# Evictions ahead of exponentials, reciprocals behind bias products, first projections in the transposes' banks, and one values projection moved to the cross half

## The chip, the cores and the metric

The kernel runs on one core of one Trainium2 chip. The metric is the time of one execution in microseconds of the device. The core has five engines that run on their own queues, each in order: TensorE (PE, matrix products), VectorE (DVE), ScalarE (ACT), GpSimd (POOL) and SyncE (SP), which here only starts transfers. They hand work to each other through semaphores.

## The reference

The kernel computes one decoder layer with the norms behind the residuals, in fp32, on 8 batches of 256 tokens of width 256:

```
x = layernorm(x + attn(x))            # 16 heads of 64, one shared k and v, l2-normed q and k, mask, 2 null keys
x = layernorm(x + xattn(x, ctx, box)) # 16 heads of 64, own k and v per head; scores get log(max(g, 1e-6)),
                                      # g = relu(sin/cos features of box distances @ Wg + bg)
x = layernorm(x + ffn(x))             # 8 trees of depth 7: silu(x W_in + b) on the nodes of the visited paths, @ W_out
```

In the second attention the kernel multiplies exp(scores) by the clipped g, which is what adding the logarithm in front of the softmax does.

## The kernel before, in words

After a setup the function `body` runs once per batch on every engine (eight times), and then a stage for the trees runs over all tokens. The order on each engine is written out by hand; nothing schedules it. A body has two halves of eleven steps (`STEPS = CH + 3`). The 16 heads go in 8 pairs. In step s of either half TensorE makes the scores of pair s, the transposes of the probabilities of pair s-2 and the products with the values of pair s-3. Pairs 0 to 7 are the first attention (the self half), pairs 8 to 15 the second (the cross half). For one pair the chain is:

- TensorE: `scores1` or `scores2` into two banks of `psS` (two pairs alternate).
- VectorE: the row maxima (`largest`, L881 and L882, or L983), and in the self half `biases` (L887), a product of the negated maxima with the query norms `q_r`.
- ScalarE: four exponentials into `ee` (L1286 or L1320); `ee` has room for three pairs.
- VectorE: in the cross half the product with g and its sums (L974); in both the reciprocal `rec` (L912, L978).
- GpSimd: `share` (L1445), the product of `ee` with `rec`.
- TensorE: `transposes` (L500) into the two banks of `psT`, one pair at a time; ScalarE and VectorE copy them out (`take_probs`, L1248, L899) to `pt`.
- TensorE: `values` (L518) into bank 0 of `psO`; VectorE or ScalarE copies the result to `o_t` (L919, L1347).

Between these steps stand pieces of other work, which the text calls fillers. On TensorE in the self half they are the projections of the cross half's keys (`project` with `xwk`, uses XK, copied out by ScalarE to `kx`, L1258) and values (`cross_values`, uses XV, to `v2`, L1272); then the output product `first_out`, and `relational`, which makes g from the box features. In the cross half they are the cross queries (XQ), and for the next batch `kv`, `tokens_t`, `queries` (QRY) and `keys_t` (KT). VectorE's fillers in the self half prepare the features of this batch (`scaled`, L820, and `whole_turns`, L827 and L828), and ScalarE turns them into sines; `geometry` and ScalarE's `distances` start the next batch's.

The banks that fillers go through are a table, `USES`: for each use in the order of the program, which engine takes it out and which bank it has. Before the change nearly every filler that ScalarE takes out has the one bank called SPARE (bank 4, `psO` bank 1), so each waits until ScalarE has taken the one before it (`use`, L354 to L359). Banks 5 and 6 are the two of `psT`. In the self half ScalarE's queue has, in each step, the exponentials first, then `take_probs`, then the filler's eviction:

```
for s in range(STEPS):                     # L1276, cut
    if s < CH:  ... four ACT.Exp ...       # L1286
    if 2 <= s < CH + 2:  take_probs(s - 2, 3 * P)
    if s < 4:  keys(s)
    elif s < CH:  cross_values(s - 4)
```

Of the kernel before, what the change touches and what calls it, by code (L numbers as in the profile page):

```python
# [29 lines left out]
CH = E // P  # L30
# [29 lines left out]
def decoder(nc, a):  # L60

    with ExitStack() as ctx:
# [100 lines left out]
        def own(lo, n):  # L163
# [44 lines left out]
        USES = ([("a", 5)] + [("a", SPARE)] * 7  # L208
# [3 lines left out]
                + [("a", SPARE)] + [("v", 5), ("v", 6)] + [("a", SPARE)] * 2  # L212
                + [("a", 5)] + [("a", SPARE)] * 5 + [("a", 0)]
# [3 lines left out]
        XK, XV = (0, 1, 2, 3), (4, 5, 6, 7)  # L217
        REL = (8, 11, 14, 16, 18, 21, 24, 27)
        PNT, OUT1, X1T = 10, 13, 20
        XQ = (23, 26, 29, 30)  # L220
        KV, XNT, KT, SS, SST, OUT2 = 31, 32, 34, 38, 39, 40
        QRY = (33, 35, 36, 37)
# [50 lines left out]
        def _(sp):  # L273
# [41 lines left out]
            def load_next(b):  # L315
# [35 lines left out]
        def _(pe):  # L351
# [71 lines left out]
            def scores1(b, p):  # L423

                if p == 0:
                    pe.wait_ge(s_ring_v, taken(b - 1, SST))
                if p >= 2:
                    pe.wait_ge(s_exp, b * 4 * NPAIR + 4 * (p - 1))
# [16 lines left out]
            def body(b, last):  # L445
# [35 lines left out]
                def transposes(p, first):  # L481
                    i = first + p
                    pe.wait_ge(s_pn, b * NPAIR + i + 1)
                    if i == 0:
                        pe.wait_ge(s_ring_a, taken(b, XK[0]))
# [57 lines left out]
                for s in range(STEPS):  # L543
                    if 1 <= s < CH:
                        scores1(b, s)
                    if s == 1 and b >= 1:
# [3 lines left out]
                    elif s < CH:  # L550
                        cross_values(s - 4)
                    if s == CH:
                        use(b, OUT1)
                        for c in range(3):
# [43 lines left out]
                def scores2(p):  # L598
# [6 lines left out]
                    if p == 4:  # L605
                        pe.wait_ge(s_ring_a, taken(b, XQ[3]))
# [13 lines left out]
                for s in range(STEPS):  # L620
                    if s < CH:
                        scores2(s)
                    if s == 0:
                        project(b, XQ[2], xwq, 2, xc_t)
                    if s == 2:
                        project(b, XQ[3], xwq, 3, xc_t)
                    if not last:
                        if s == 2:
                            kv(b)
                        if s == 3:  # L630
                            tokens_t(b)
                        if s == 4:
                            queries(b, 0)
                        if s == 6:
                            keys_t(b)
# [973 lines left out]
```

## Time and profile before

| | us |
|---|---|
| median of three runs (lowest to highest) | 1413.78 (1410.35 to 1415.51) |
| the profiled execution, its own time | 1413.15 |
| its span, from the first to the last instruction | 1411.4 |
| TensorE busy (share of the span) | 1180.5 (84%) |
| VectorE busy | 838.9 (59%) |
| ScalarE busy | 657.6 (47%) |
| GpSimd busy | 349.4 (25%) |
| mean granted TensorE clock | 0.929 of full speed |

TensorE's busy time includes stretches at the lower clock, so it is more than its work at full speed. The sections below take the second batch (body 1) for all readings; its first exponential starts at 349.29 us and that of the third batch at 487.63 us.

### The profile page before, as it was taken

The page shows a single profiled execution, that of the slowest core. Times are in us where ns is not written, and L with a number is a line of the kernel's source. Part 1 is how long each engine was busy: PE and PEld are TensorE (multiplying, and loading weights), DVE is VectorE, ACT ScalarE, POOL GpSimd, SP SyncE. Part 2 cuts the span into 40 slices and gives each one's busy share as a digit, 9 for nine tenths or more (in the row PEclk, how much of TensorE's full clock was granted, in tenths as well). Part 3 has the DMA queues.
Part 4 walks back from the last instruction along what each step waited for, and adds up shares of the span by engine and source line. Part 5 has one row for each costly group of instructions (what it writes and reads, how often), then busy time and mean ns, then how long its engine had stood idle before and what let it go on. Part 6 is the DMA issues. An engine that isn't in the chain of part 4 may idle for free.

```text
span 1411.4 us, 19395 instructions
## 1 busy us (share of the span) xinstructions
PE 1180.5 (84%) x7089; PEld 828.1 (59%) x7105; DVE 838.9 (59%) x1948; ACT 657.6 (47%) x1535; POOL 349.4 (25%) x443
## 2 busy tenths in 40 slices
PE   4279887979796979788968887888888879999997
PEld 3146664756474657565746565656655656666665
DVE  4767647774766576556765675576566643334343
ACT  2454655556555654564556545554555342211211
POOL 0631333133303330343033313331332130000000
PEclk9689998999998999899989998999899999999999
DMA  6110000010000001000100010000000300000000
GB/s 233 36 46 16 26 9 1 16 34 1 1 21 29 1 8 30 13 0 9 34 8 1 8 34 9 1 8 26 1 1 1 124 1 0 1 15 15 1 16 15
DMA packets 14776, 30.04 MB, mean 21 GB/s; under 512 B 4762, under 2 KB 8602, under 8 KB 13082
## 3 DMA queue, kind: packets, MB, share of 16 engines
q1 hardware_dynamic: 14682, 28.80, 6.5%
q8 instruction: 57, 0.93, 0.3%
q14 instruction: 37, 0.30, 0.1%
HBM read 25.03 MB, written 3.77 MB: 20 GB/s over the span
## 4 chain that ended last, share of the span: by engine, by line
PE 55%; DVE 19%; ACT 12%; issue 7%; POOL 5%; SPq 1%; DMA 1%; another core or an unknown queue 0%; POOLq 0%; DVEq 0%; ACTq 0%
PE psO L367 8%; PE psO L534 8%; PE psT L500 6%; PE psS L713 6%; PE psO L738 6%; PE psO L518 5%; ACT ee L1286 5%; ACT ee L1320 4%; DVE ee L974 4%; POOL q_r L1422 4%; DVE nmx L983 3%; PE psS L468 3%; PE psO L527 3%; DVE sbias L887 3%; PE psT L468 2%
## 5 line engine op out<-in xcount | busy, mean ns | idle before, releaser
L1445 POOL TENSOR_TENSOR ee<-ee,rec 128x512 f32<-128x512 f32 (+1 forms) x256 | 236.9, 936 | 223.8 <-DVE rec L978 223.8
L1286 ACT ACTIVATE ee<-psS,sbias,q_r 128x130 f32<-128x130 f32 (+1 forms) x256 | 127.7, 509 | 141.6 <-DVE sbias L887 141.6
L500 PE MATMUL psT<-ident,ee 128*128 128x128 f32 x896 | 139.3, 303 | 53.9 <-issue 48.8
L899 DVE COPY pt<-psT 128x384 f32<-128x384 f32 (+1 forms) x96 | 57.7, 601 | 211.3 <-PE psT L500 210.0
L500 PEld LDWEIGHTS psT<-ident,ee 128*128 128x128 f32 x896 | 123.0, 160 | 89.9 <-issue 81.3
L1320 ACT ACTIVATE ee<-psS,nmx 128x256 f32<-128x256 f32 x256 | 100.3, 475 | 119.6 <-DVE nmx L983 119.6
L518 PE MATMUL psO<-pt,v 128*64 128x256 f32 (+1 forms) x1024 | 127.7, 371 | 0.4 <-ACT pt L1248 0.4
L1401 ACT ACTIVATE g<-psS,inb 128x512 f32<-128x512 f32 x64 | 44.0, 687 | 169.4 <-DVE g L1139 157.6
L713 PE MATMUL psS<-g,w_a 128*128 128x512 f32 x256 | 118.2, 605 | 0.9 <-ACT g L1391 0.9
L738 PE MATMUL psO<-w_b,g 128*128 128x256 f32 x512 | 115.6, 379 | 0.0
L974 DVE CUSTOM_DVE_ANT_0 ee<-ee,g 128x256 f32<-128x256 f32 x256 | 93.5, 422 | 32.8 <-ACT ee L1320 32.8
L738 PEld LDWEIGHTS psO<-w_b,g 128*128 128x128 f32 x512 | 97.3, 190 | 16.0
L1248 ACT ACTIVATE pt<-psT 128x384 f32<-128x384 f32 (+2 forms) x128 | 83.8, 655 | 44.5 <-PE psT L500 44.3
L527 PE MATMUL psO<-xwv,inb 128*128 128x512 f32 x128 | 68.3, 659 | 32.7 <-ACT kx L1258 23.8
L367 PE MATMUL psO<-xc_t,w_a 128*128 128x256 f32 x192 | 62.8, 484 | 35.5 <-ACT kb L1233 29.1
L518 PEld LDWEIGHTS psO<-pt,v 128*64 128x64 f32 x1024 | 63.3, 139 | 44.4 <-issue 25.6
L1139 DVE TENSOR_SCALAR g<-psS,inb 128x512 bf16<-128x512 f32 x32 | 24.0, 751 | 107.3 <-PE psS L713 107.3
L367 PE MATMUL psO<-inb,xwk 128*128 128x256 f32 x192 | 61.1, 473 | 31.2 <-ACT kx L1258 30.5
L1445 POOL TENSOR_TENSOR pn<-ee,rec 128x4 f32<-128x4 f32 x128 | 25.8, 202 | 228.2 <-DVE rec L912 228.2
L534 PE MATMUL psO<-w_a,o_t 128*128 128x256 f32 x256 | 66.7, 400 | 17.0 <-ACT v L1272 17.0
L612 PE MATMUL psS<-kx,q_t 64*128 64x256 f32 x512 | 77.2, 423 | 2.9 <-ACT ee L1320 2.9
L713 PEld LDWEIGHTS psS<-g,w_a 128*128 128x128 f32 x256 | 49.4, 195 | 50.2 <-issue 48.7
(182 smaller groups left out, 2137.4 us busy)
## 6 DMA issues: line engine op xcount, KB each, us to landing
w_b<-lr_d SPq DMA_DIRECT2D x24, 192.0 KB
inb<-in_x SPq DMA_DIRECT2D x8, 256.0 KB, 2.6
inb<-in_x_t SPq DMA_DIRECT2D x8, 256.0 KB, 2.7
inb<-in_box_i SPq DMA_DIRECT2D x8, 256.0 KB, 3.5
inb<-in_ctx_t SPq DMA_DIRECT2D x8, 256.0 KB, 2.6
w_a<-in_w_in SPq DMA_DIRECT2D x1, 2048.0 KB, 8.7
w_b<-in_w SPq DMA_DIRECT2D x1, 2048.0 KB, 8.3
out<-g SPq DMA_DIRECT2D x16, 128.0 KB, 1.8
```

The source lines that it names most:

```text
L367: mm = nc.tensor.matmul(o[:, cc * S:(cc + 1) * S], w[:, k, c * P:(c + 1) * P], src[:, k, :], start=(k == 0), stop=(k == KD - 1))
L500: mm = nc.tensor.transpose(psT[:, hh, lo:lo + P], src, ident[:, :])
L518: mm = nc.tensor.matmul(o, lhs, rhs, start=(j == 0), stop=(j == NT - 1))
L527: mm = nc.tensor.matmul(o, ctx_t[:, k, t * P:(t + 1) * P], xwv[:, k, n * 512:(n + 1) * 512], start=(k == 0), stop=(k == KD - 1))
L534: mm = nc.tensor.matmul(o[:, t * D:(t + 1) * D], o_t[:, c, t * P:(t + 1) * P], w[:, c, :], start=(c == 0 and t == 0), stop=(c == CH - 1 an ...
L713: mm = nc.tensor.matmul(psS[:, 2 * (u % 2) + c, :], w_in[:, k, w * P:(w + 1) * P], x_cols[n % 2][:, k, :], start=(k == 0), stop=(k == KD - 1))
L738: mm = nc.tensor.matmul(o, m_t[u % 2][:, c, t * P:(t + 1) * P], w_2[:, 2 * tree + c, :], start=first, stop=final)
L974: steps.append(nc.vector.tensor_tensor_reduce(e, e, g[:, t, 2 * (s - 1) + hh, :], 1.0, 0.0, ALU.mult, ALU.add, psum_e[:, i, 2 * t + hh:2 * ...
L1248: nc.scalar.activation(pt[:, i % 2, 0:halves, 0:n], psT[:, 0:halves, 0:n], ACT.Copy).then_inc(s_pta, 1)
L1286: nc.scalar.activation(ee[:, s % 3, t, hh, 0:n], psS[:, 2 * (s % 2) + hh, lo:lo + n], ACT.Exp, bias=sbias[:, s, j:j + 1], scale=q_r[:, t, ...
L1320: nc.scalar.activation(ee[:, i % 3, t, hh, NULLS:NULLS + S], psS[:, 2 * (i % 2) + hh, t * S:(t + 1) * S], ACT.Exp, bias=nmx[:, i, j:j + 1] ...
L1445: return nc.gpsimd.tensor_tensor(dst, ee[:, i % 3, t, :, lo:lo + n], rec[:, i, 2 * t:2 * t + 2].unsqueeze(2).broadcast_to([P, 2, n]), ALU. ...
```

## The change

No operation is added or dropped. Operations change their place in the queues, and fillers their banks:

- ScalarE, self half: the eviction of a filler stands ahead of the exponentials of its step (from step 1 on); the sines of parts 2 and 3 come one step later. Cross half: the evictions of `cross_values(3)`, `kv`, `tokens_t` and `queries` stand ahead of the exponentials, `keys_t` behind the last `queries`; `distances` is moved from the time of the relational products to behind the cross queries and to steps 3 and 5.
- VectorE, self half: `maxima` of pair s stands ahead of the reciprocal of pair s-1, and the feature pieces are spread one per step, their last ones and the norm of the batch before (`x2`) into the last three steps; `geometry` goes behind the statistics of `x1`, and the eviction of relational product 2 behind that norm.
- TensorE: the key projection of step 1 gets the second bank of `psT`; the values projections run in the order 0, 2, 1, and the fourth moves from step 7 of the self half to step 2 of the cross half; the first output product moves from step 8 to step 7. The fourth cross query is a step earlier and in a bank of `psT`, where `kv` was; `kv`, `tokens_t` and `queries(0)` are a step later; `keys_t` goes to step 8, in a bank of `psS`.
- SyncE: the load of the next `x` goes ahead of that of the next context, which now waits for the fourth values projection in the cross half, and the separable factors come behind it.
- Setup: the same order for its `queries` and `keys_t`.

The core of the diff:

```
-        USES = ([("a", 5)] + [("a", SPARE)] * 7
+        USES = ([("a", 5), ("a", 6)] + [("a", SPARE)] * 5
...
-        XK, XV = (0, 1, 2, 3), (4, 5, 6, 7)
+        XK, XV = (0, 1, 2, 3), (4, 6, 5, 30)
...
 # SyncE, load_next
+                sp.wait_ge(s_ring_v, taken(b, OUT1))
+                sp.dma_start(x_in, a["x"][b + 1]).then_inc(s_x, 16)
                 sp.wait_ge(s_ring, through(b, XV[3]))
                 sp.dma_start(ctx_t, a["ctx_t"][b + 1]).then_inc(s_ctx, 16)
-                sp.wait_ge(s_ring_v, taken(b, OUT1))
-                sp.dma_start(x_in, a["x"][b + 1]).then_inc(s_x, 16)
 # TensorE, transposes
                     if i == CH:
                         pe.wait_ge(s_ring_v, taken(b, REL[7] + 1))
-                        if not last:
-                            pe.wait_ge(s_ring_a, taken(b, KV))
+                        pe.wait_ge(s_ring_a, taken(b, XQ[3]))
 # TensorE, self half
-                    elif s < CH:
-                        cross_values(s - 4)
+                    elif s < CH - 1:
+                        cross_values((0, 2, 1)[s - 4])
+                    if s == CH - 1:
+                        use(b, OUT1)
+                        first_out(0)
 # TensorE, cross half
+                    if s == 1:
+                        project(b, XQ[3], xwq, 3, xc_t)
                     if s == 2:
-                        project(b, XQ[3], xwq, 3, xc_t)
+                        cross_values(3)
                     if not last:
-                        if s == 2:
+                        if s == 3:
                             kv(b)
...
                         if s == 6:
-                            keys_t(b)
                             queries(b, 1)
...
                         if s == CH:
                             pe.wait_ge(s_exp, b * 4 * NPAIR + 4 * (NPAIR - 1))
                             queries(b, 3)
+                            keys_t(b)
 # VectorE, self half
+                    if 1 <= s < CH:
+                        maxima(b, s, then)
                     if 1 <= s <= CH:
                         dve.wait_ge(s_exp, b * 4 * NPAIR + 4 * s)
                         nc.vector.reciprocal(rec[:, s - 1, :], psum_e[:, s - 1, :]).then_inc(s_rec, 1)
-                    if 1 <= s < CH:
-                        maxima(b, s, then)
...
-                relational(2, 0)
+                if last:
+                    relational(2, 0)
+                else:
+                    geometry(b, then)
                 dve.wait_ge(s_rstd, powers(b, LN1_POW))
                 normalise([x1[:, t, :] for t in range(NT)], x1).then_inc(s_x1, 1)
+                if not last:
+                    relational(2, 0)
 # ScalarE, self half
                 for s in range(STEPS):
+                    if 1 <= s < 4:
+                        keys(s)
+                    elif 4 <= s < CH - 1:
+                        cross_values((0, 2, 1)[s - 4])
                     if s < CH:
                         act.wait_ge(s_bias, b * NPAIR + s + 1)
...
 # ScalarE, cross half
                 for s in range(STEPS):
                     i = CH + s
+                    if s == 2:
+                        cross_values(3)
+                    if not last:
+                        if s == 3:
+                            kv(b)
+                        if s == 4:
+                            tokens_t(b)
+                        if s >= 5 and s < CH:
+                            act.wait_ge(s_rec, b * NPAIR + CH + min(s - 4, 3))
+                            queries(b, s - 5)
                     if s < CH:
                         act.wait_ge(s_bias, b * NPAIR + i + 1)
...
                     if not last:
+                        if s == 3:
+                            distances(b, 2)
+                        if s == 5:
+                            distances(b, 3)
```

How the queues stand before and after, at three places. Lines are those of each kernel's own file (the changed one is up to five lines longer at these places). First ScalarE in the self half, at the step of pair 3, where `kx` is the eviction of a key projection, `ee` the exponentials and `pt` the copy of transposed probabilities. Before:

```order
L1286 ACTIVATE ee,psum_e<-psS,sbias,q_r 128x130 [waits s_tr,s_bias]
L1286 ACTIVATE ee,psum_e<-psS,sbias,q_r 128x130
L1286 ACTIVATE ee,psum_e<-psS,sbias,q_r 128x258 x2
L1248 ACTIVATE pt<-psT 128x384 [waits s_tr]
L1258 ACTIVATE kx<-psO,vec 128x256 [waits s_ring]
L1258 ACTIVATE kx<-psO,vec 128x256
```

After:

```order
L1259 ACTIVATE kx<-psO,vec 128x256 [waits s_ring]
L1259 ACTIVATE kx<-psO,vec 128x256
L1291 ACTIVATE ee,psum_e<-psS,sbias,q_r 128x130 [waits s_tr,s_bias]
L1291 ACTIVATE ee,psum_e<-psS,sbias,q_r 128x130
L1291 ACTIVATE ee,psum_e<-psS,sbias,q_r 128x258 x2
L1249 ACTIVATE pt<-psT 128x384 [waits s_tr]
```

The two evictions move from the end of the step to its start, in front of the exponentials that they used to follow.

Second, VectorE in the self half at a step with a scaling of features: `rec` is the reciprocal of the pair before, `nmx` and `sbias` the maxima and bias products of this pair, `feat` and `xn` the feature pieces. Before:

```order
L912 RECIPROCAL rec<-psum_e 128x4 [waits s_exp]
L881 TENSOR_REDUCE nmx<-psS 128x2 [waits s_sc]
L882 TENSOR_REDUCE nmx<-psS 128x2
L887 TENSOR_TENSOR sbias<-nmx,q_r 128x4 [waits s_v]
L899 COPY pt<-psT 128x384 [waits s_pv,s_tr]
L919 COPY o_t<-psO 128x256 [waits s_pv]
L820 SCALAR_TENSOR_TENSOR feat<-feat,fconst,kl_i 128x1024 [waits s_fln]
```

After:

```order
L884 TENSOR_REDUCE nmx<-psS 128x2 [waits s_sc]
L885 TENSOR_REDUCE nmx<-psS 128x2
L890 TENSOR_TENSOR sbias<-nmx,q_r 128x4 [waits s_v]
L917 RECIPROCAL rec<-psum_e 128x4 [waits s_exp]
L902 COPY pt<-psT 128x384 [waits s_pv,s_tr]
L922 COPY o_t<-psO 128x256 [waits s_pv]
L823 SCALAR_TENSOR_TENSOR feat<-feat,fconst,kl_i 128x1024 [waits s_fln]
```

The reciprocal, which releases GpSimd, moves from ahead of the reductions to behind the bias product.

Third, TensorE in steps 1 and 2 of the cross half: `L612` (after: `L614`) are the scores, `xwq` a cross query projection, `wkv` the next batch's `kv`, `xwv` the values projection, `L500` the first transposes of this half. Before:

```order
L612 MATMUL psS<-kx,q_t 128x256 x4
L612 MATMUL psS<-kx,q_t 128x256 [waits s_exp,s_ring_a]
L612 MATMUL psS<-kx,q_t 128x256 x3
L367 MATMUL psO<-xc_t,xwq 128x256 [waits s_ring_a]
L367 MATMUL psO<-xc_t,xwq 128x256 x3
L378 MATMUL psT<-wkv,inb 128x128 [waits s_ring_v,s_xt]
L378 MATMUL psT<-wkv,inb 128x128 x3
L500 MATMUL psT<-ident,ee 128x128 [waits s_pta,s_ring_a,s_ptv,s_ring_v,s_pn]
```

After:

```order
L614 MATMUL psS<-kx,q_t 128x256 x4
L367 MATMUL psT<-xc_t,xwq 128x256 [waits s_ring_v]
L367 MATMUL psT<-xc_t,xwq 128x256 x3
L614 MATMUL psS<-kx,q_t 128x256 [waits s_exp,s_ring_a]
L614 MATMUL psS<-kx,q_t 128x256 x3
L527 MATMUL psO<-xwv,inb 128x512 [waits s_ring_a]
L527 MATMUL psO<-xwv,inb 128x512
L500 MATMUL psT<-ident,ee 128x128 [waits s_pta,s_ring_a,s_ptv,s_ring_v,s_pn]
```

The query projection comes ahead of the third scores and no longer waits for ScalarE; the transposes' wait on `s_ring_a`, before for the eviction of `kv`, is now for that of this query projection; a values projection fills the place in front of them.

## Rows read from the trace of the kernel before

**Rows 1.** The page: busy time of the engines; shares of the chain by engine.

```profile
PE 1180.5 (84%) x7089; PEld 828.1 (59%) x7105; DVE 838.9 (59%) x1948; ACT 657.6 (47%) x1535; POOL 349.4 (25%) x443
...
PE 55%; DVE 19%; ACT 12%; issue 7%; POOL 5%; SPq 1%; DMA 1%; another core or an unknown queue 0%; POOLq 0%; DVEq 0%; ACTq 0%
```

**Rows 2.** Busy time by stretch, second batch: length, PE, PEld, DVE, ACT, POOL, clock, DMA.

```profile
349.29:391.89 42.60, 32.03 (x190) 19.98 (x188) 31.27 (x58) 24.05 (x82) 14.28 (x31) 0.92 0.02 7
391.89:421.42 29.53, 29.53 (x255) 23.25 (x257) 19.55 (x42) 13.91 (x25) 2.18 (x4) 1.00 0.03 10
421.42:465.75 44.33, 32.72 (x192) 23.78 (x189) 28.82 (x91) 23.02 (x54) 15.08 (x16) 0.85 0.10 28
465.75:487.63 21.88, 21.88 (x150) 16.06 (x149) 10.57 (x26) 14.49 (x23) 9.29 (x5) 1.00 0.00 1
```

**Rows 3.** Timeline, self half, TensorE: start, us, operation, idle before it and releaser.

```profile
356.50 3.43 PE L367 MATMUL psO<-inb,xwk 128*128 128x256 f32 x8 [3.81 <-ACT kx L1258]
...
360.76 0.93 PE L438 MATMUL psS<-kb,q_t 64*128 64x130 f32 x8
...
362.14 1.99 PE L367 MATMUL psO<-inb,xwk 128*128 128x256 f32 x8
...
363.98 0.82 PE L500 MATMUL psT<-ident,ee 128*128 128x128 f32 x6
...
364.72 0.87 PE L518 MATMUL psO<-pt,v 128*64 128x256 f32 x8
...
365.52 0.93 PE L438 MATMUL psS<-kb,q_t 64*128 64x130 f32 x8
```

**Rows 4.** Timeline, self half, the other engines.

```profile
349.09 0.16 DVE L887 TENSOR_TENSOR sbias<-nmx,q_r 128x4 f32<-128x4 f32 x1 [0.57 <-POOL q_r L1422]
...
351.41 0.18 DVE L912 RECIPROCAL rec<-psum_e 128x4 f32<-128x4 f32 x1 [2.15 <-ACT ee L1286]
...
352.54 1.06 DVE L887 TENSOR_TENSOR sbias<-nmx,q_r 128x4 f32<-128x4 f32 x1
352.54 1.04 POOL L1445 TENSOR_TENSOR ee<-ee,rec 128x512 f32<-128x512 f32 x1
...
353.63 0.46 ACT L1286 ACTIVATE ee<-psS,sbias,q_r 128x130 f32<-128x130 f32 x1 [1.53 <-DVE sbias L887]
...
355.61 0.84 ACT L1258 ACTIVATE kx<-psO,vec 128x256 f32<-128x256 f32 x2
...
360.87 0.49 ACT L1248 ACTIVATE pt<-psT 128x384 f32<-128x384 f32 x1
...
379.77 1.28 DVE L820 SCALAR_TENSOR_TENSOR feat<-feat,fconst,kl_i 128x1024 f32<-128x1024 f32 x1
```

**Rows 5.** Timeline: a norm of `x2`, and two rows of the relational stretch.

```profile
363.72 0.73 DVE L783 TENSOR_SCALAR x<-x,ln_m,ln_r 128x256 f32<-128x256 f32 x2
...
404.66 0.40 DVE L947 COPY pn_t<-psS 32x256 f32<-32x256 f32 x1
...
406.83 1.13 PE L577 MATMUL psO<-vw,pn_t 32*128 32x256 f32 x4
```

**Rows 6.** Timeline, cross half, ScalarE and TensorE.

```profile
424.08 1.57 ACT L1320 ACTIVATE ee<-psS,nmx 128x256 f32<-128x256 f32 x4 [1.86 <-DVE nmx L983]
...
435.40 1.75 ACT L1214 ACTIVATE feat<-c_i,ncj 128x256 f32<-128x256 f32 x4
...
435.78 1.94 PE L500 MATMUL psT<-ident,ee 128*128 128x128 f32 x8 [6.03 <-issue]
...
441.19 1.57 ACT L1320 ACTIVATE ee<-psS,nmx 128x256 f32<-128x256 f32 x4 [2.83 <-DVE nmx L983]
...
443.46 1.06 ACT L1248 ACTIVATE pt<-psT 128x1024 f32<-128x1024 f32 x1
...
445.61 1.57 ACT L1320 ACTIVATE ee<-psS,nmx 128x256 f32<-128x256 f32 x4 [1.09 <-DVE nmx L983]
...
456.54 3.75 PE L367 MATMUL psO<-xc_t,w_a 128*128 128x256 f32 x8 [3.93 <-ACT kb L1233]
```

More of the change, by code:

```diff
@@ L549, in body @@
                         project(b, XK[s], xwk, s, ctx_t)
-                    elif s < CH:
-                        cross_values(s - 4)
+                    elif s < CH - 1:
[3 more added lines that the diff above has]
+                        first_out(0)
                     if s == CH:
-                        use(b, OUT1)
-                        for c in range(3):
+                        for c in range(1, 3):
                             first_out(c)
@@ L641, in body @@
                             queries(b, 3)
+                            keys_t(b)
                     if s == CH:
-                        pe.wait_ge(s_ring_a, taken(b, XQ[3] if last else QRY[2]))
+                        pe.wait_ge(s_ring_a, taken(b, XV[3] if last else QRY[2]))
                         for c in range(3):
@@ L667, in _ @@
             pe.wait_ge(s_nk, 1)
-            queries(-1, 0)
+            for n in range(4):
+                queries(-1, n)
             keys_t(-1)
-            for n in range(1, 4):
-                queries(-1, n)
             pe.wait_ge(s_wout, 16)
@@ L929, in body @@
                             normalise([x2[:, NT * (b - 1) + t, :] for t in range(NT)], x1).then_inc(s_seq, 1)
-                    if 3 <= s < 5:
-                        whole_turns(b - 1, 1, s - 3, then)
-                    if s == 5:
-                        scaled(b - 1, 2, then)
-                    if 6 <= s < CH:
-                        whole_turns(b - 1, 2, s - 6, then)
-                    if s == CH:
-                        scaled(b - 1, 3, then)
-                        whole_turns(b - 1, 3, 0, then)
-                    if s == CH + 1:
-                        whole_turns(b - 1, 3, 1, then)
-                        if not last:
-                            geometry(b, then)
                 for half in range(2):
@@ L1297, in body @@
                         sine(1)
-                    if s == CH + 1:
+                    if s == CH + 2:
                         sine(2)
                         sine(3)
-                if not last:
-                    distances(b, 0)
-                    distances(b, 1)
                 o = bank(b, X1T)
@@ L1348, in body @@
                                              bias=bv[:, s - 3:s - 2]).then_inc(s_ota, 1)
+                    if not last and s == CH:
+                        act.wait_ge(s_rec, b * NPAIR + CH + 4)
+                        queries(b, 3)
+                        keys_t(b)
                     if 2 <= s < CH + 2:
@@ L1365, in _ @@
             log_widths(-1)
-            queries(-1, 0)
+            for n in range(4):
+                queries(-1, n)
             act.wait_ge(s_nk, 1)
             keys_t(-1)
-            for n in range(1, 4):
-                queries(-1, n)
             for n in range(3):
@@ L1463, in body @@
                     step.then_inc(s_pn, 1)
-                    if not last and i == CH + 2:
+                    if not last and i == CH + 3:
                         key_power(b)
```

78 lines of the change are left out of this document (33 added, 45 removed).

## The prediction

> **What bounds the kernel now.** I read the page first: TensorE is busy for 84% of the span and 55% of the chain is its work, while VectorE and ScalarE hold 31% of the chain although neither is busy for 60% [rows 1]. So TensorE is the bound in part of each batch, and in the rest the engines wait for each other. Which part, the table by stretch tells [rows 2]. A batch takes 138.34 us in four stretches: the steps of the self half (42.60), its output and relational products (29.53), the cross half to its last group of exponentials (44.33), and the end (21.88). In the second and fourth TensorE is busy without a gap, at a clock of 1.00. In the first it idles for 42.60 - 32.03 = 10.57 us and in the third for 11.61, with the clock at 0.92 and 0.85. All that a change of order can win lies in these two.
>
> The timelines show what ends the idle time. In the self half a key projection starts 3.81 us late, released by ScalarE's eviction of the projection before it [rows 3]: one bank serves both, and that eviction (0.84 us) stands behind the exponentials, which waited 1.53 us for the bias product [rows 4]. After the wait the projection takes 3.43 us where the next, coming without one, takes 1.99 [rows 3]: near twice, as between the clock's levels of 1.2 and 2.4 GHz. The bias product takes 1.06 us instead of 0.16, and ends with GpSimd's multiplication [rows 4]: the reciprocal releases GpSimd, and VectorE's next operation on SBUF is held until it is through. In the cross half the first transposes start after 6.03 idle us; the profile names no releaser, but in the code they wait for the eviction of `kv` from their bank, behind two more operations on ScalarE. Later `queries` wait 3.93 us for `keys_t`, and take 3.75 instead of 1.99 [rows 6].
>
> **The self half after.** Let T be the start of a step's scores on TensorE. At full clock the projection follows at T+1.38, the transposes at T+3.22, the values at T+3.96 and the next scores at T+4.76 [rows 3]. With the changed order:
>
> - ScalarE takes the projection at T+3.3 and is done at T+4.15; the exponentials (353.63 to 355.61, 1.98 [rows 4]) end at T+6.2, the copy (0.49) at T+6.7. The next step's transposes need that copy at T+7.98 and the scores of the pair after next need the exponentials at T+9.5. Spare: 1.3 and 3.3 us. The next projection finds its bank empty (T+4.15 against T+6.14).
> - VectorE's reductions and bias product end near T+3.1, before ScalarE is free at T+4.15, so they are off the path. The reciprocal follows; GpSimd ends 2.17 us after it starts (351.41 to 352.54 + 1.04 [rows 4]), at T+5.3 for the pair before. Its transposes come at T+7.98.
>
> So a step costs TensorE's 4.76. From the first exponential to the scores of pair 2 I take 2.5 (the exponentials' 1.98 and two hand-offs); step 2 has no values yet, 4.76 - 0.80 = 3.96; steps 3 to 6 are 19.04; in step 7 an output product of four matmuls (half of a projection's 1.84) replaces a projection, 3.84. Sum 29.3 against 42.60: a gain of 13.3. This is 1.8 above TensorE's warm work there, so it asks no more than that the waits go.
>
> **The relational stretch.** It loses an output product (0.92) and TensorE has no slack in it [rows 2], so every delay of VectorE shows. VectorE is busy there for 19.55 of 29.53 us and gets two pairs of `whole_turns` (each under the 1.28 of a scaling [rows 4]) and the norm of `x2` (0.73 [rows 5]): room on the whole, but not at two points. The copy of the null probabilities ends at 405.06, and its product starts at 406.83 [rows 5], a spare of 1.77; one `whole_turns` and the norm, some 1.8, now come directly ahead: I take 0.3. `geometry` delays the norm of `x1` and with it the eviction of relational product 2, whose banks product 5 needs: 0.8. Ends: nothing, or all that is put ahead (1.8 and about as much for `geometry`), 3.6. Net I take a loss of 0.2.
>
> **The cross half after.** The start is the same, exponentials 2.66 us after the scores (424.08 [rows 6]). The first transposes no longer wait for `kv` but for the fourth cross query, taken after the second exponentials; the values projection of 1.9 us fills that gap. Where nothing else delays, a step is the loop of ScalarE and VectorE, 445.61 - 441.19 = 4.42 [rows 6]: three steps, 13.3. Steps 4 and 6 have `distances` in front on ScalarE. From exponentials to the end of the wide copy it needs 443.46 + 1.06 - 441.19 = 3.33, then 1.75 for `distances` [rows 6]: 5.1; with the two-operation eviction of `queries`, 5.6. Steps 5 and 7 I take at 4.6, as a query projection fills TensorE. Sum 33.2 against 465.75 - 424.08 = 41.67: 8.5. In the end stretch TensorE is full; `keys_t` and a late copy join it: 0.4 back. Net 8.1. Ends: 10.7 if all steps keep 4.42 and the end stays; nothing if ScalarE's evictions hold each step as the old waits did.
>
> **The rest.** Of SyncE's loads `x` starts no later, and the next context, box and factors some 10 us later, for use half a batch on: nothing. Exponentials' table load: ScalarE has `distances` ahead of it until 0.2 us before the maxima arrive. This and five other places have under 0.5 us to spare; at 0 to 3.0 a batch I take 0.8. The setup waits for weights and features: nothing. The last batch has no `kv` or `queries` in its cross half, so I count no gain there. The tree stage is unchanged.
>
> **Sum.** A batch gains 13.3 - 0.2 + 8.1 - 0.8 = 20.4, seven of them 142.8; the last 13.3 - 0.2 - 0.8 = 12.3. Together 155.1. The profiled execution took 1413.15 (span 1411.4), which gives 1258.0; it is 0.6 below the median of the runs, so I leave it there. Its own range, with the ends above: 1234 (no margins lost, steps at the loop's rate) to 1292 (3.0 a batch lost, 2.0 more in the relational stretch).
>
> **Rivals.**
>
> A. *VectorE becomes the bound of the self half.* GpSimd's multiplication used to run beside reductions that read PSUM, and now runs beside copies from PSUM and the feature pieces on SBUF. Should these be held as the bias product was, VectorE's step is 1.04 (reductions) + 0.16 + 2.17 (reciprocal to GpSimd's end) + 1.28 = 4.65, against TensorE's 4.76: level. Without it, two copies much like ScalarE's 0.49 take the place of 2.0 of waiting, about 3.7. If hand-offs make the held step 5.3, six steps of eight batches lose 0.5 each: 26, 1284. For it speaks the bias product's row; against it that the pieces are last in their step, when GpSimd is nearly through. The Trainium skill (SBUF — State Buffer, Who interferes with whom) says that VectorE and GpSimd share a port pair under an exclusive lock, held for a whole instruction, that operations with two SBUF inputs and 2-port copies contend for it, and that `tensor_reduce` never does. By that rule the held step is the right one, as the bias product's 1.06 against 0.16 agrees; the forecast above would stand with no room left, and this rival has its chance.
>
> B. *Only the self half pays.* ScalarE, with `distances` inside the cross half's steps, is late for each copy, and TensorE waits as before: 7 x 8.1 = 57 less, 1315. For it: two steps already come out above 4.42. Against: ScalarE is busy for 23.02 of 44.33 there [rows 2].
>
> C. *The margins close, too,* and TensorE fills most of what idle time I left in the cross half: 1258 - 31 = 1227.
>
> D. *Slower.* Evictions ahead put ScalarE's head at the mercy of TensorE: eviction, exponentials, copy, transposes and values then follow one another, 3.22 + 0.84 + 1.98 + 0.49 + 0.74 + 0.80 = 8.07 a step. With 8.07 - 5.7 (42.60 over 7.5 steps) a step in six steps of eight batches, 114 is lost and 57 won in the cross half: 1470. It decides from 6.9 a step on. For it: the queue is in order. Against: each transposes need the copy of a pair one step older, with 1.3 spare.
>
> E. *No change:* the waits removed only uncover equal ones, 1413. TensorE's work leaves 22 us a batch, so they would have to come back wholly.
>
> **How the numbers follow.** The forecast has 0.64, A 0.13, B 0.08, C 0.05, D 0.07, E 0.03. A measurement of this kernel can tell some 0.5% from no change, 7 us; faster by more is all but D and E: 0.90; within it 0.03; slower 0.07. The range takes in the forecast's own, A and, by a little, B, and leaves C, D and E out: 1234 to 1316.
>
> **What would show it.** In the profile after: exponentials of the self half 4.7 to 4.8 us apart from pair 3 on; bias products at 0.16; no projection above 2.1 us; TensorE's idle time below 3 us in the first stretch and some 6 in the third; the first transposes of the cross half within 1 us of the values projection. Wrong would be TensorE waiting in the self half for VectorE's bias products (A), or for copies behind `distances` (B), or in the relational stretch for more than 2 us.

## The result and the profile after

The changed kernel takes 1229.03 us (median of four runs, 1226.92 to 1229.38) against 1412.16 (four runs, 1410.35 to 1415.51): a ratio of 0.870, interval 0.868 to 0.872. That is 29 us less than the 1258 forecast, and 5 below the lower end of the range. The profiled execution took 1229.38 (span 1227.6). The page's busy times and shares of the chain, against [rows 1]:

```profile
PE 1120.7 (91%) x7089; PEld 781.2 (64%) x7105; DVE 812.2 (66%) x1948; ACT 651.5 (53%) x1535; POOL 365.2 (30%) x443
...
PE 69%; DVE 11%; POOL 8%; issue 7%; ACT 2%; SPq 1%; DMA 1%; another core or an unknown queue 0%; POOLq 0%; DVEq 0%; ACTq 0%
```

TensorE's share of the chain rose from 55 to 69%; VectorE and ScalarE fell from 31 to 13. The table by stretch is of the same batch as in the rows ahead, with the columns and cuts of [rows 2]. It is the third of the eight (body 2), not the second: in the kernel before, the first exponentials of the batches start at 72.52, 211.80 and 349.29 us.

```profile
299.90:327.36 27.46, 26.89 (x189) 17.76 (x187) 24.30 (x49) 21.08 (x73) 13.04 (x26) 1.00 0.01 1
327.36:357.99 30.63, 29.11 (x252) 22.38 (x252) 24.03 (x52) 12.83 (x27) 5.60 (x9) 1.00 0.03 10
357.99:392.93 34.94, 31.90 (x208) 22.31 (x206) 27.49 (x91) 26.99 (x64) 14.70 (x16) 1.00 0.15 42
392.93:413.92 20.99, 20.47 (x141) 14.68 (x138) 10.57 (x26) 13.67 (x21) 9.58 (x5) 1.00 0.01 2
```

The batch fell from 138.34 to 114.02 us: the self half gained 15.14, the relational stretch lost 1.10, the third stretch gained 9.39 and the end 0.89. Seven times 24.32 and 14.0 in the last batch (15.14 - 1.10) are 184.3; the two profiled executions lie 183.8 apart. So close a match is in part luck: from the first exponentials of the first batch to those of the last (72.52 to 1037.81 us before, 71.92 to 869.47 after) the seven gained 167.7, 23.96 each, and the last batch with all behind it gained 15.5, where the forecast had 12.3; 0.6 lies ahead of them. TensorE's idle time in the first stretch fell from 10.57 to 0.57, and its clock is 1.00 in all four: the time of slowed matmuls went with the waits. TensorE's steps in the self half (timeline: start, us, operation), against [rows 3]:

```profile
306.12 0.93 PE L439 MATMUL psS<-kb,q_t 64*128 64x130 f32 x8
...
307.22 1.95 PE L367 MATMUL psO<-inb,xwk 128*128 128x256 f32 x8
309.00 0.82 PE L500 MATMUL psT<-ident,ee 128*128 128x128 f32 x6
309.75 0.87 PE L518 MATMUL psO<-pt,v 128*64 128x256 f32 x8
310.55 0.93 PE L439 MATMUL psS<-kb,q_t 64*128 64x130 f32 x8
```

No row has a wait, and scores follow scores after 4.43 us (four steps, 306.12 to 323.80, average 4.42) where 4.76 were forecast. Most of what is left of waiting stands in the relational stretch and the cross half (timeline; the bracket is the idle time before and its releaser):

```profile
327.95 1.28 DVE L823 SCALAR_TENSOR_TENSOR feat<-feat,fconst,kl_i 128x1024 f32<-128x1024 f32 x1
...
328.06 1.23 POOL L1445 TENSOR_TENSOR pn<-ee,rec 128x4 f32<-128x4 f32 x1
...
330.33 0.88 PE L500 MATMUL psT<-ident,ee 128*128 128x128 f32 x6 [0.97 <-POOL ee L1445]
...
349.56 0.60 PE L458 MATMUL psS<-w_b,lr_c 75*128 75x256 bf16 x4 [0.55 <-DVE g L908]
...
371.68 1.06 PE L500 MATMUL psT<-ident,ee 128*128 128x128 f32 x8 [0.86 <-issue]
...
375.76 1.05 ACT L1249 ACTIVATE pt<-psT 128x1024 f32<-128x1024 f32 x1
...
376.91 1.06 PE L500 MATMUL psT<-ident,ee 128*128 128x128 f32 x8 [1.49 <-issue]
...
393.54 1.99 PE L367 MATMUL psS<-xc_t,w_a 128*128 128x256 f32 x8
```

### The profile page after: what moved, and what is told of

It is laid out like the page before. It is cut to its first block, busy times and chain, and to the rows that moved or that the text cites. A ratio compares the mean times of both kernels' runs of the same rounds, so it can differ in the third digit from the quotient of the medians.

```text
span 1227.6 us, 19419 instructions
## 1 busy us (share of the span) xinstructions
PE 1120.7 (91%) x7089; PEld 781.2 (64%) x7105; DVE 812.2 (66%) x1948; ACT 651.5 (53%) x1535; POOL 365.2 (30%) x443
## 4 chain that ended last, share of the span: by engine, by line
PE 69%; DVE 11%; POOL 8%; issue 7%; ACT 2%; SPq 1%; DMA 1%; another core or an unknown queue 0%; POOLq 0%; DVEq 0%; ACTq 0%
PE psO L367 9%; PE psO L518 8%; PE psT L500 8%; PE psS L716 7%; PE psO L741 7%; PE psO L534 6%; PE psS L614 5%; PE psO L527 5%; POOL q_r L1422 4%; PE psS L439 2%; PE psS L469 2%; POOL ee L1445 2%; DVE g L908 2%; POOL pn L1445 2%; ACT ee L1291 1%
## 5 line engine op out<-in xcount | busy, mean ns | idle before, releaser
L500 PE MATMUL psT<-ident,ee 128*128 128x128 f32 x896 | 120.6, 275 | 40.8 <-issue 30.2
L500 PEld LDWEIGHTS psT<-ident,ee 128*128 128x128 f32 x896 | 101.9, 141 | 79.1 <-issue 58.4
L741 PEld LDWEIGHTS psO<-w_b,g 128*128 128x128 f32 x512 | 97.3, 190 | 16.1
L1422 POOL TENSOR_TENSOR ln_r<-ln_v,mhalf 128x2 f32<-128x2 f32 x24 | 17.4, 726 | 229.4 <-DVE ln_v L782 229.4
L1445 POOL TENSOR_TENSOR pn<-ee,rec 128x4 f32<-128x4 f32 x128 | 41.5, 324 | 118.8 <-DVE rec L917 118.8
L984 DVE TENSOR_REDUCE nmx<-psS 128x4 f32<-128x1024 f32 x64 | 76.6, 1197 | 0.1
L1422 POOL TENSOR_TENSOR g<-g,mhalf 128x4 f32<-128x4 f32 x4 | 4.0, 1007 | 242.5 <-DVE g L1171 242.5
L614 PE MATMUL psS<-kx,q_t 64*128 64x256 f32 x512 | 72.7, 403 | 0.0
L1154 DVE SCALAR_TENSOR_TENSOR g<-psT,inb,g 128x512 f32<-128x512 f32 x64 | 45.1, 746 | 40.6 <-PE psT L728 19.9
```

What stands on the lines that cost most here:

```text
L500: mm = nc.tensor.transpose(psT[:, hh, lo:lo + P], src, ident[:, :])
L614: mm = nc.tensor.matmul(psS[:, 2 * (i % 2) + hh, t * S:(t + 1) * S], q_t[rows, p, t * P:(t + 1) * P], kx[rows, p, :], start=True, stop=True)
L741: mm = nc.tensor.matmul(o, m_t[u % 2][:, c, t * P:(t + 1) * P], w_2[:, 2 * tree + c, :], start=first, stop=final)
L984: nc.vector.tensor_reduce(nmx[:, i, :].rearrange("p (t h) -> p t h", t=NT), four, AX.X, ALU.max, negate=True).then_inc(s_bias, 1)
L1445: return nc.gpsimd.tensor_tensor(dst, ee[:, i % 3, t, :, lo:lo + n], rec[:, i, 2 * t:2 * t + 2].unsqueeze(2).broadcast_to([P, 2, n]), ALU. ...
```

## The experiments

Times are medians; each stands against the changed kernel's 1229.03, and the kernel before ran beside all of them at 1412 to 1413.

**Self half: evictions and reciprocals, apart and together.** ScalarE's evictions go back behind the exponentials (`undo_evict`), VectorE's reciprocals ahead of the maxima (`undo_rec`); `undo_both` has both edits.

```diff
-                    if 1 <= s < 4:
-                        keys(s)
...
                     if 2 <= s < CH + 2:
                         take_probs(s - 2, 3 * P)
+                    if 1 <= s < 4:
+                        keys(s)
...
-                    if 1 <= s < CH:
-                        maxima(b, s, then)
                     if 1 <= s <= CH:
...
+                    if 1 <= s < CH:
+                        maxima(b, s, then)
```

> Only ScalarE's self-half evictions (keys and values fillers) go back behind the exponentials and the probability copy of their step; the reciprocals stay behind the bias products. Theory 1 (the evictions' place closed the circle: filler matmuls, transposes, probability copy, eviction, next filler): the wait of the filler on the eviction comes back in the trace, and most of the 15.1 us that the self half of a batch gained is lost: +80 us or more over the changed kernel's 1229. Theory 2 (the bias products of 1.06 instead of 0.16 were the brake, evictions came late only because the exponentials did): the product stays at 0.16, the exponentials stay early, and at most +15 us is lost.

> Only VectorE's self-half reciprocals go back ahead of the maxima and bias products; the evictions stay ahead of the exponentials. The bias product should again lie under GpSimd's multiplication and take 1.06 instead of 0.16. Theory 1 (the exponentials have slack once no eviction stands behind them, and a VectorE operation held by GpSimd in one place is not held in another): at most +10 us. Theory 2 (VectorE has only about 0.25 us of idle time in a step of 4.42, so 0.9 more a step lengthens it by some 0.65): 0.65 x 6 steps x 8 batches is about +31 us, with an upper end of 0.9 x 6 x 8 = +43 us.

> Evictions and reciprocals of the self half both go back; left of the change are the banks of the first two fillers, the fourth values projection in the cross half, the cross half's order and the output product in the seventh step. By the two traces the self half gave 15.1 us in a batch, of which 1.3 belong to the seventh step: if the parts that stay do not depend on the two that go, 8 x 13.8 = +110 us over the changed kernel, about 1340. If the parts that are left gain nothing by themselves without the faster self half (rival), it comes out near the kernel before, 1400 or more. The sum of the two single undoings tells whether they overlap: below this one's loss if each part alone already holds part of the gain, above it if both close the same wait.

Measured: 1238.65 (+9.6), 1253.16 (+24.1) and 1286.49 (+57.5). The first two fall nearer to theory 2, so the evictions' place alone is not what gave the self half its gain; and both together lose far more than the 33.7 of the two, yet not the 110 expected, so half the gain lay elsewhere. With the evictions back the bias products stay at 0.16, and TensorE waits for `kx` again, 0.49 before transposes and 1.15 before a projection:

```profile
310.09 1.99 PE L367 MATMUL psO<-inb,xwk 128*128 128x256 f32 x8 [1.15 <-ACT kx L1259]
```

The timeline with the reciprocals back (VectorE, then ScalarE):

```profile
311.53 0.18 DVE L915 RECIPROCAL rec<-psum_e 128x4 f32<-128x4 f32 x1 [0.58 <-ACT ee L1291]
...
312.66 1.06 DVE L890 TENSOR_TENSOR sbias<-nmx,q_r 128x4 f32<-128x4 f32 x1
...
313.76 0.46 ACT L1291 ACTIVATE ee<-psS,sbias,q_r 128x130 f32<-128x130 f32 x1 [1.60 <-DVE sbias L890]
```

The reciprocal waits for the exponentials of the pair before, the bias product behind it is held again, and the next exponentials wait for that: a loop from 309.34 to 313.76, 4.42 us, in which no pair can run ahead. In the changed kernel the first exponentials stand 3.41, 2.67 and 3.97 us apart (299.90, 303.31, 305.98, 309.95), with this loop 4.36, 4.42 and 4.42 (from 304.98). That is 3.15 in three steps, and the batch as a whole lost 2.9 (116.9 against 114.0). From the fourth pair on the loop goes on, but its 4.35 to 4.43 cost little against the changed kernel's 4.23 to 4.43. Theory 2's time was nearer than its reason, as `vector_more` shows below.

**Self half: VectorE's pieces and the second filler's bank.** `undo_pieces` puts the feature pieces and the norm of `x2` back into the steps of the kernel before; `undo_three` does so beside `undo_both`; `undo_bank` has the second key projection in the spare bank again; `undo_four` has all four.

```diff
-                    if s in (1, 4, 7):
-                        scaled(b - 1, s // 3, then)
...
+                    if s == 1:
+                        scaled(b - 1, 0, then)
+                        whole_turns(b - 1, 0, 0, then)
...
-        USES = ([("a", 5), ("a", 6)] + [("a", SPARE)] * 5
+        USES = ([("a", 5)] + [("a", SPARE)] * 6
```

> Only VectorE's pieces of the distance features and the x2 normalisation go back to the steps in which the kernel before had them: steps 1 and 2 of the self half carry some 3.1 us more than now, the ninth and tenth so much less; reciprocals, evictions and geometry stay as changed. Theory 1 (VectorE is level with TensorE in the self half, about 0.25 us idle in a step of 4.42, so a load piled into two steps cannot be caught up before the eighth exponentials): 2 to 3 us in each batch, +16 to +25 over the changed kernel's 1229. Rival (TensorE alone sets the step and two steps of depth hide the pile): at most +5 us.

> Evictions, reciprocals and VectorE's pieces of the self half all go back; the first two fillers keep their two transpose banks. With evictions and reciprocals back alone, the exponentials of the self half stood 33.95 us apart from first to last, against 39.59 in the kernel before and 27.30 in the changed one. Theory 1 (the pieces are the part of the gain that is still missing): back to about 39.6, 5.6 x 8 = +45 us over the run with both undone, some 1331. Rival (the second filler's bank made that part): at most +10 over that run, under 1297.

> Only the second keys projection goes back from the free transpose bank to the spare bank (with the wait on the last output sum a step earlier, as in the kernel before). Theory 1 (with the evictions ahead of the exponentials the spare bank is free before its next filler comes, the second bank gives nothing by itself): at most +4 us over the changed kernel's 1229. Rival (the second bank is a part of the self half's gain in its own right, since it lets the third filler start without any eviction): 1 us or more in each batch, +8 us and up.

> As the run with evictions, reciprocals and VectorE's pieces back (1299.4), and the second keys projection on the spare bank too. What of the self half stays changed is the order of the values projections and the seventh step with the output product. In that run the exponentials of the second batch's self half stood 36.8 us apart from first to last, against 39.6 in the kernel before. Theory 1 (with late evictions the second bank saves the third filler one wait on an eviction): +2.8 us in each batch, +22, about 1322. Rival (the seventh step and the order of the values projections are the rest): at most +5, under 1305.

Measured: 1245.12 (+16.1), 1299.39 (+12.9 over `undo_both`), 1227.67 (no difference) and 1325.91 (+26.5 over `undo_three`). The pieces alone come to the lower end of theory 1, `undo_three` nearer to its rival, `undo_bank` and `undo_four` to theory 1. With the pieces back, VectorE's queue between two bias products of the same batch reads:

```profile
303.14 0.16 DVE L890 TENSOR_TENSOR sbias<-nmx,q_r 128x4 f32<-128x4 f32 x1
...
304.66 1.67 DVE L823 SCALAR_TENSOR_TENSOR feat<-feat,fconst,kl_i 128x1024 f32<-128x1024 f32 x1
306.36 1.30 DVE L830 TENSOR_SCALAR xn<-feat 128x512 f32<-128x512 f32 x1
307.70 0.69 DVE L831 TENSOR_TENSOR feat<-feat,xn 128x512 f32<-128x512 f32 x1
...
309.49 0.16 DVE L890 TENSOR_TENSOR sbias<-nmx,q_r 128x4 f32<-128x4 f32 x1
```

The product of pair 2 comes 6.35 us after that of pair 1; in the changed kernel it is 4.29 (301.02 to 305.31). That is a load piled into few steps; that VectorE has no room at all, which theory 1 gave as the reason, `vector_more` tests below. `undo_bank` is the clearest case of cover: worth nothing alone, 26.5 us where the evictions are late. With all four back TensorE's timeline, and the table by stretch around the projection, show the kernel before again [rows 3]:

```profile
329.42 3.78 PE L367 MATMUL psO<-inb,xwk 128*128 128x256 f32 x8 [3.82 <-ACT kx L1265]
```

```profile
329.00:333.00 4.00, 3.58 (x9) 2.76 (x10) 2.50 (x5) 1.76 (x7) 1.92 (x4) 0.50 0.00 0
```

A wait of 3.82, and behind it a projection at a granted clock of 0.50, 1.2 GHz, that takes 3.78 instead of 1.95. The four alone sum to 48.5, together they cost 96.9.

**Is VectorE level with TensorE there?** One more copy per step:

```diff
+                        then(nc.vector.tensor_copy(o_t[:, s - 3, :], psO[:, 0, 0:S]))
                         nc.vector.tensor_copy(o_t[:, s - 3, :], psO[:, 0, 0:S]).then_inc(s_ot, 1)
```

> One more copy of 0.42 us on VectorE in each step of the self half that copies an output (the same copy twice, eight a batch). Theory 1 (VectorE is level with TensorE there, about 0.25 us idle in a step of 4.42, less 0.07 for the link between the two copies): 0.2 to 0.4 us in each of five or six full steps, +8 to +20 us. Rival (TensorE sets the step alone, VectorE's idle time and the two steps of depth take the copy): at most +3 us.

Measured: 1226.45, 2.6 less than without the copy, but the two kernels' runs overlap (1225.33 to 1227.67 here), so no difference is shown. The rival holds: VectorE's load is not the bound. In the timeline one wait of TensorE gets shorter and another comes:

```profile
325.84 0.20 POOL L1446 TENSOR_TENSOR pn<-ee,rec 128x4 f32<-128x4 f32 x1
325.85 0.42 DVE L923 COPY o_t<-psO 128x256 f32<-128x256 f32 x1
325.99 1.04 POOL L1446 TENSOR_TENSOR ee<-ee,rec 128x512 f32<-128x512 f32 x1
326.19 1.92 DVE L823 SCALAR_TENSOR_TENSOR feat<-feat,fconst,kl_i 128x1024 f32<-128x1024 f32 x1
...
340.36 1.13 PE L579 MATMUL psO<-vw,pn_t 32*128 32x256 f32 x4 [0.45 <-DVE pn_t L944]
```

The copy moves the scaling behind GpSimd's small product, which then takes 0.20 instead of 1.23. Now the scaling is held (1.92 instead of 1.28), and the transposes behind wait 0.41 instead of 0.97. In return the product of the null probabilities waits 0.45 for their copy, and the batch is only 0.17 shorter (113.85 against 114.02).

**The end of the batch.** The last query projection waits for all sixteen pairs:

```diff
-                            pe.wait_ge(s_exp, b * 4 * NPAIR + 4 * (NPAIR - 1))
+                            pe.wait_ge(s_exp, b * 4 * NPAIR + 4 * NPAIR)
```

> The last query projection of a batch waits for the exponentials of all sixteen pairs instead of the first fifteen, which is how the prediction had read it. Theory 1 (the misread count is what the end of the batch was over-priced by): the projection starts when the last exponentials are through, about 1.0 to 1.2 us later than now, and nothing behind it gives that back: +7 to +8 us in seven batches. Rival (the end of the batch is set by ScalarE's and VectorE's chain behind it, so the wait only moves idle time from the seventh transposes to the projection): under +3 us.

Measured: 1235.13 (+6.1). The projection, without a wait in the changed kernel (393.54 above), has one:

```profile
393.86 1.99 PE L367 MATMUL psS<-xc_t,w_a 128*128 128x256 f32 x8 [0.93 <-ACT ee L1331]
```

Seven times 0.93 is 6.5: theory 1, its price somewhat too high.

**Cross half.** `undo_cross`: ScalarE's evictions behind the exponentials. `undo_kv`: keys and values back in step 2 and the transposes' bank, for which the fourth cross query takes the spare bank. `undo_keys_t`: the keys' transposes back in step 6. `undo_cross3`: all three.

```diff
-                        pe.wait_ge(s_ring_a, taken(b, XQ[3]))
+                        pe.wait_ge(s_ring_a, taken(b, XQ[3] if last else KV))
...
-                        if s == 3:
+                        if s == 2:
                             kv(b)
...
                         if s == 6:
+                            keys_t(b)
                             queries(b, 1)
```

> In the cross half alone ScalarE's evictions (the fourth values projection, keys and values, tokens, queries) go back behind the step's exponentials; which projection TensorE does in which step stays changed. Theory 1 (the place of the evictions is what took the cross half's eight exponentials from 41.7 to 32.3 us): most of 9.4 x 7 = 66 us comes back, +40 to +66. Rival (the staggering of the projections over the steps did it, since none now follows directly on one that needs the same bank): at most +15 us.

> In the cross half the keys-and-values projection goes back to step 2 and into the transposes' first bank, and the first transposes wait for its eviction again; the fourth cross query takes the spare bank in step 1; evictions stay ahead of the exponentials. Theory 1 (this bank made the 6.03 us wait of the kernel before, and with it most of the 9.4 us that the cross half's exponentials gained): the first transposes wait for two evictions and a projection behind step 2's values projection, some 2 to 4 us in each of seven batches, +14 to +28. Rival (with the evictions ahead the bank is free in time, and its place alone is worth nothing): at most +4 us.

> In the cross half the transposes of the keys go back from the end to step 6, ahead of that step's query projection on the same spare bank; their evictions stay ahead of the exponentials. Theory 1 (the projection waits for the eviction directly ahead of it, 3.93 us in the kernel before, and this was a second part of the cross half's gain): 1 to 2 us a batch with the eviction ahead of the exponentials, less 0.3 that the end then saves, +5 to +12. Rival (the eviction ahead of the exponentials removes it already): within 3 us of 1229.

> The place of ScalarE's evictions in the cross half (alone +11.6), the bank and step of keys and values, and the step of the keys' transposes all go back; the fourth values projection stays in step 2. Theory 1 (together they are what took the eight exponentials from 41.7 to 32.3 us, and each alone is half covered by the others, as in the self half): +50 to +75 over 1229, more than the sum of the three alone. Rival (the rest lies elsewhere, as in the places of the distances on ScalarE): the sum of the three, under +45.

Measured: 1240.62 (+11.6), 1239.64 (+10.6), 1257.39 (+28.4), together 1295.19 (+66.2, more than the 50.6 of the three): theory 1 of the last run. Of the three alone the first falls to its rival, the second between its two, and the third goes past theory 1's 12. What each brings back, one row from the timeline of each in that order; for `undo_keys_t` with what ScalarE did ahead of the eviction waited for:

```profile
374.13 1.13 PE L378 MATMUL psO<-wkv,inb 128*128 128x128 f32 x8 [1.99 <-ACT v L1273]
```

```profile
370.95 1.98 PE L527 MATMUL psO<-xwv,inb 128*128 128x512 f32 x4 [1.38 <-ACT q_t L1267]
```

```profile
391.24 1.05 ACT L1250 ACTIVATE pt<-psT 128x1024 f32<-128x1024 f32 x1
...
392.14 1.73 ACT L1216 ACTIVATE feat<-c_i,ncj 128x256 f32<-128x256 f32 x4
...
394.38 1.97 PE L367 MATMUL psO<-xc_t,w_a 128*128 128x256 f32 x8 [2.85 <-ACT kb L1235]
```

```profile
414.95 3.64 PE L367 MATMUL psO<-xc_t,w_a 128*128 128x256 f32 x8 [4.28 <-ACT kb L1235]
```

In `undo_kv` the wait is for the spare bank, which the fourth cross query now holds; the first transposes, from which theory 1 expected the loss, wait 0.69, as long as in the changed kernel. Even with all three back they wait 1.81, so no run brings back the 6.03 of [rows 6]. The keys' transposes are the largest single part: behind them a projection needs the bank at once, and ScalarE is still at the wide copy and `distances`. The last row answers to the 3.93 and 3.75 of [rows 6].

**Beyond the change.** `probs_ahead` puts ScalarE's copies in the cross half ahead of the exponentials; `better` moves the third scaling with its pieces, the norm of `x2` and the geometry as well.

```diff
+                    if 2 <= s < CH + 2:
+                        take_probs(CH + s - 2, 4 * P)
                     if s < CH:
                         act.wait_ge(s_bias, b * NPAIR + i + 1)
...
-                    if s in (1, 4, 7):
-                        scaled(b - 1, s // 3, then)
+                    if s in (1, 4, CH):
+                        scaled(b - 1, min(s // 3, 2), then)
...
                     for half in range(2):
                         relational(n, half)
+                if not last:
+                    geometry(b, then)
```

> In the cross half ScalarE's copy of the probabilities of pair s-2 moves from behind the step's exponentials and output eviction to ahead of the exponentials; all else as changed. The trace of the changed kernel has TensorE idle 0.69, 0.86, 1.49 and 0.52 us before transposes of this half, the longest behind the wide copy of an odd pair (1.05 us) that stands behind the output eviction. Theory 1 (those waits are on that copy): 1.5 to 3 us a batch, -10 to -20 us. Rival (ScalarE's exponentials start late in turn, and the chain exponentials, VectorE's products, GpSimd's multiplication, transposes grows by the 0.67 to 1.05 of a copy): no gain, up to +10 us.

> As the run with the probability copies ahead, and two more waits taken away: the third scaling of the features moves from step 7 to step 8 of the self half, behind GpSimd's multiplication that it held (the small one took 1.23 us instead of 0.20, and the transposes of pair 6 waited 0.97), with the x2 normalisation ahead of that step's copy; and the geometry moves behind the evictions of relational product 5, so that products 2 to 4 leave their banks 1.7 us earlier (product 5 waited 0.55). Theory 1 (each of these waits is on TensorE's path): 0.97 + 0.55 a batch, -10 to -12 us more than that run. Rival (VectorE is level with TensorE, so moved work makes another wait of its size): within 4 us of that run.

Measured: 1208.36 (-20.7) and 1204.04 (-25.0; 0.852 of the kernel before, 0.851 to 0.853). The first is theory 1. The wide copy runs right behind its transposes, in time in which ScalarE had waited for the maxima; of the 0.86 and 1.49 a wait of 0.63 for GpSimd is left:

```profile
366.66 1.02 ACT L1249 ACTIVATE pt<-psT 128x1024 f32<-128x1024 f32 x1 [0.30 <-PE psT L500]
...
369.91 1.09 PE L500 MATMUL psT<-ident,ee 128*128 128x128 f32 x8 [0.63 <-POOL ee L1445]
```

Of the other two waits (0.97 and 0.55) `better` got back about half; it has no wait at product 5, but

```profile
323.39 0.85 PE L500 MATMUL psT<-ident,ee 128*128 128x128 f32 x6 [0.42 <-issue]
...
336.28 1.13 PE L579 MATMUL psO<-vw,pn_t 32*128 32x256 f32 x4 [0.53 <-DVE pn_t L943]
```

so 4.3 us in place of 10 to 12, near the rival: the moved pieces made the copy of the null probabilities late.

## Why the prediction was right and wrong

The direction, the two halves that pay and the order of their sizes held; the size fell short by 3.9 us in a batch (24.3 against 20.4). By the terms of the sum:

- **The self half's step (13.3 forecast, 15.14 measured) failed at "the projection follows at T+1.38".** That row was taken as free of waits [rows 3], since the timeline of TensorE shows none. The weight loads of the same projection show one:

```profile
362.14 1.59 PEld L367 LDWEIGHTS psO<-inb,xwk 128*128 128x128 f32 x8 [0.29 <-ACT kx L1258]
```

  Afterwards it is 1.10 (306.12 to 307.22), and the step 4.42. Steps 3 to 6 took 17.68 instead of 19.04, step 7 3.56 instead of 3.84, the way to the scores of pair 2 2.15 instead of 2.5, step 2 4.07 instead of 3.96: 1.9 in all. The text had the hint itself: its 29.3 was "1.8 above TensorE's warm work", and a step that TensorE bounds has no such remainder. And the same trace has a step without a wait, two steps on, with a values projection in place of the key projection; there scores follow scores after 4.41:

```profile
374.90 0.93 PE L438 MATMUL psS<-kb,q_t 64*128 64x130 f32 x8
...
375.99 1.94 PE L527 MATMUL psO<-xwv,inb 128*128 128x512 f32 x4
...
379.31 0.93 PE L438 MATMUL psS<-kb,q_t 64*128 64x130 f32 x8
```

- **The reason given for that gain was half of it.** Both waits, of projections on evictions and of exponentials on held bias products, are gone (each product takes 0.16). But the prediction gives the second bank no part in the gain, and of the pieces it asks only whether they do harm. In the runs the four parts cover for each other: with those two back 57.5 us are lost, and 96.9 only when all four go back.
- **The relational stretch** lost 1.10 instead of 0.2. By the starts of the same matmuls in both timelines, the delay by `geometry` was 0.70 (forecast 0.8), the null probabilities cost 0.06 (0.3). Missed was GpSimd's product held behind a scaling, 0.97, with 0.06 more in the transposes behind that wait (0.88 instead of 0.82); and the moved output product saved 0.69, not 0.92.
- **The cross half** gained 9.40 from first to last exponentials (8.5 forecast). Its steps with `distances` came to 4.77 and 5.26 instead of 5.1 and 5.6. Here too the evictions' place is only one of three parts, and not the largest (11.6 us alone).
- **The end (0.4 back forecast, 0.89 gained) failed at "`keys_t` and a late copy join it".** I had read the last query projection as waiting for the last pair's exponentials. The wait's number leaves the last pair out, so it starts right behind the values (393.54), 0.61 after the last exponentials begin, where the kernel before had 2.44 (468.19). `wait_last_exp` prices the difference at 6.1 us, 0.9 of the 1.3 that this term was off in a batch; the rest was not traced.
- **The margins** (0.8 a batch) were not lost. Together: 1.8 - 0.9 + 0.9 + 1.3 + 0.8 = 3.9.

What came is nearest to rival C, named with 1227 and a chance of 0.05. Of its two parts the margins came, and of the idle time left in the cross half about half went (3.04 us in the third stretch against some 6); that its number is so near is in part luck, since it keeps the step of 4.76, and that miss makes some 15 of the 29 us (1.84 in eight batches). A's mechanism occurs (pieces of 1.28 take 1.67 to 1.92 when held) but sets no step, as `vector_more` shows. B came only in small: no wait of TensorE in the cross half is above 1.5 us, though some of it hangs on ScalarE's copies, as `probs_ahead` shows. D did not come: from pair 3 on the exponentials of the self half stand 4.23 to 4.43 apart, where 4.7 to 4.8 were named as the sign. The range was too high since its lower end kept the step of 4.76 as certain.

Open: `undo_four` and `undo_cross3` together give back 163 of 183 us, if their losses add up, which no run with both shows. The other 20 would lie with the output product in step 7, the fourth values projection, the places of `geometry` and `distances` and the order of SyncE's loads; these were not tried one by one.

## What to carry to other kernels

Where the forecast is that one engine fills a stretch, price it by that engine's own work there, and read its weight loads too before a gap counts as free of waits. When several edits remove waits of one loop, undoing one tells little: undo them in growing sets. And read the number that a semaphore wait asks for, not only its name.

## What was unexpected of the hardware

The hold between VectorE and GpSimd goes both ways and falls on whoever comes second: a scaling of 1.28 us that began 0.11 ahead stretched GpSimd's product of 128x4 from 0.20 to 1.23, and TensorE waited 0.97 for it; with the order turned the product takes 0.20, and the scaling, behind GpSimd's next product, 1.92. The Trainium skill (SBUF — State Buffer, Who interferes with whom) says that the one that issues first keeps the shared pair for its whole instruction and the other stops entirely; these two rows agree, to some 0.2 us.
